# An LSTM and graph kernel: the last two quads of the last chunk in pairs, eight idle products for eleven, and new orders on every engine

### What does this kernel compute?

```python
def gnn(x, adj):                                   # x [128 batch, 128 time, 128 features], adj [128, 128]
    h = relu(einsum('ts,bsh->bth', adj, x @ Wg0 + bg0))
    h = relu(einsum('ts,bsh->bth', adj, h @ Wg1 + bg1))
    for p in (1, 2, 3, 4):                         # level p: an LSTM over each window of p time steps
        windows = h cut into T // p windows of p steps
        h[:, last step of each window, :] = last LSTM state of the window
    return h

def mix(x, adj):                                   # three weights; diagonal, upper and lower part of adj
    return diag(adj) @ (x @ W[0]) + triu(adj, 1) @ (x @ W[1]) + tril(adj, -1) @ (x @ W[2]) + bias

x = layernorm(x + gnn(x, adj))
x = layernorm(x + mix(x, adj))
```

### What does the change do?

Eight idle products are made in place of eleven. The lists of SyncE, TensorE, ScalarE, VectorE and GpSimd are rewritten from the first chunk to the last, with other banks on TensorE. Of chunk 7's last layer the quad from sequence 12 is now the third and the one from 8 the last, and both are taken in pairs; before, the quad from 8 came third and whole and that from 12 last in pairs. The helpers can now cut the units of level 4 in two for chunks listed in HALVED, and HALVED is empty. Of the lists the diff shows the start and the end.

```diff
@@ -12,10 +12,13 @@
 BANK = 512
 WSCALE = 64.0
 EPS = 1e-5
-WARM_UP = 11
+WARM_UP = 8
 GSLOTS = 2
 GI, GF, GG, GO = range(4)
 GATE_NAMES = "ifgo"
+HALVED = ()
+FINAL = ("430", "432", "433")
+
 
 
 
...
-        st/5.88 st/6.08 st/6.88 st/7.04 st/7.44 st/7.84 st/7.c2 st/7.e2
+        st/5.88 st/6.08 st/6.88 st/7.44 st/7.04 st/7.c2 st/7.e2 st/7.a2 st/7.82
...
-        x/0.100:670 gh/1.0:45 gz/1.1:23 x/0.102:167 gy/1.0:45 x/0.101:023 x/0.103:167 gh/1.1:23 gk/1.0:45 gz/2.0:23
-        x/0.200:016 x/1.100:745 x/1.101:023 x/0.201:167 x/0.210:4052 r/0.210 x/0.211:1367 r/0.211 x/0.300:405
...
-        a/5.84:7 w/6.1:6 w/6.0:5 w/6.2:4 w/6.3:3 a/5.c4:7 w/6.7:2 w/6.4:6 x/7.430:0153 r/7.430 w/6.5:4 w/6.6:7
-        a/6.04:5 w/6.b:3 w/6.9:4 w/6.8:5 w/6.a:6 a/6.44:2 w/6.d:7 w/6.c:0 w/6.f:1 w/6.e:6 a/6.84:2 w/7.3:3 w/7.0:7
-        w/7.2:0 w/7.1:1 a/6.c4:2 w/7.6:6 w/7.7:4 w/7.4:5 w/7.5:7 a/7.04:2 w/7.a:3 w/7.b:1 w/7.9:0 w/7.8:2 a/7.44:6
-        w/7.d:7 w/7.c:4 w/7.e:5 w/7.f:3 a/7.84:6 a/7.c2:2 a/7.e2:3
+        x/0.100:670 gh/1.0:45 gz/1.1:23 x/0.102:167 x/0.101:045 x/0.103:230 gy/1.0:45 gh/1.1:67 wp/.:1 gk/1.0:45
+        gz/2.0:23 x/0.200:067 gy/1.1:01 x/1.100:645 x/1.101:723 x/0.210:0164 r/0.210 x/0.201:572 gh/2.0:01 gk/1.1:45
...
+        r/7.420 w/5.9:2 w/5.a:0 a/5.c4:1 w/6.7:4 w/6.4:2 w/6.5:5 w/6.6:6 a/5.84:7 x/7.430:0135 r/7.430 w/6.1:2
+        w/6.0:4 w/6.2:3 w/6.3:5 a/6.44:7 w/6.d:6 w/6.c:4 w/6.f:2 w/6.e:5 a/6.04:3 w/6.b:0 w/6.8:1 w/6.9:4 w/6.a:5
+        a/6.c4:7 w/7.6:6 w/7.7:4 w/7.4:1 w/7.5:5 a/6.84:7 w/7.2:0 w/7.3:6 w/7.0:4 w/7.1:7 a/7.44:1 w/7.d:5 w/7.c:6
+        w/7.e:2 w/7.f:3 a/7.04:4 w/7.9:7 w/7.a:0 w/7.b:1 w/7.8:6 a/7.c2:3 a/7.e2:2 a/7.a2:5 a/7.82:4
     """,
...
-        ev/6.2 sq/6.4 sq/6.7 act/7.430g act/7.430i act/7.430f act/7.430o sq/6.5 sq/6.6 th/7.430 ev/6.5 ev/6.4 ev/6.7
-        ev/6.6 sq/6.b sq/6.8 sq/6.a sq/6.9 ev/6.a sq/6.d ev/6.9 ev/6.8 ev/6.b sq/6.c sq/6.f sq/6.e ev/6.d ev/6.c
-        ev/6.f ev/6.e sq/7.0 sq/7.3 sq/7.1 sq/7.2 ev/7.0 ev/7.1 ev/7.3 ev/7.2 sq/7.6 sq/7.7 sq/7.4 sq/7.5 ev/7.6
-        ev/7.7 ev/7.4 ev/7.5 sq/7.b sq/7.a sq/7.9 sq/7.8 ev/7.a ev/7.b ev/7.8 ev/7.9 sq/7.d sq/7.c sq/7.f sq/7.e
-        ev/7.d ev/7.c ev/7.f ev/7.e
...
+        ev/5.9 ev/5.8 ev/5.a ev/5.b sq/6.4 sq/6.5 sq/6.7 sq/6.6 ev/6.5 ev/6.4 ev/6.7 ev/6.6 act/7.430g act/7.430i
+        act/7.430f act/7.430o sq/6.1 sq/6.0 th/7.430 sq/6.2 sq/6.3 ev/6.0 ev/6.1 ev/6.3 ev/6.2 sq/6.d sq/6.c sq/6.f
+        sq/6.e ev/6.d ev/6.c ev/6.f ev/6.e sq/6.b sq/6.8 sq/6.9 sq/6.a ev/6.9 ev/6.8 ev/6.a ev/6.b sq/7.7 sq/7.6
+        sq/7.4 sq/7.5 ev/7.6 ev/7.7 ev/7.4 ev/7.5 sq/7.3 sq/7.2 sq/7.0 sq/7.1 ev/7.3 ev/7.2 ev/7.0 ev/7.1 sq/7.c
+        sq/7.d sq/7.e sq/7.f ev/7.d ev/7.c ev/7.f ev/7.e sq/7.b sq/7.a sq/7.8 sq/7.9 ev/7.a ev/7.b ev/7.8 ev/7.9
...
-        ig/7.430 fc/7.430 c/7.430 o/5.c4 h/7.430 vv/6.04 u/7.84 ss/6.04 rr/6.44 uh/7.84 u/7.04 ul/7.84 vv/6.44
-        uh/7.04 ss/6.44 ul/7.04 o/6.04 u/7.44 rr/6.84 uh/7.44 o/6.44 ul/7.44 vv/6.84 u/7.c4 rr/6.c4 ss/6.84 uh/7.c4
-        vv/6.c4 ul/7.c4 ss/6.c4 o/6.84 rr/7.04 o/6.c4 vv/7.04 ss/7.04 rr/7.44 o/7.04 vv/7.44 ss/7.44 rr/7.84 o/7.44
-        vv/7.84 ss/7.84 rr/7.c2 vv/7.c2 rr/7.e2 ss/7.c2 o/7.84 vv/7.e2 ss/7.e2 o/7.c2 o/7.e2
...
+        rr/5.84 h/7.420 vv/5.84 ss/5.84 o/5.c4 rr/6.44 o/5.84 ig/7.430 fc/7.430 c/7.430 h/7.430 u/7.84 u/7.04
+        vv/6.44 uh/7.04 rr/6.04 ul/7.04 ss/6.44 u/7.44 vv/6.04 o/6.44 rr/6.c4 ss/6.04 uh/7.44 uh/7.84 ul/7.44
+        ul/7.84 vv/6.c4 o/6.04 ss/6.c4 rr/6.84 u/7.c4 uh/7.c4 vv/6.84 ul/7.c4 o/6.c4 rr/7.44 ss/6.84 vv/7.44 ss/7.44
+        o/6.84 rr/7.04 o/7.44 vv/7.04 ss/7.04 rr/7.c2 rr/7.e2 o/7.04 vv/7.c2 ss/7.c2 vv/7.e2 ss/7.e2 rr/7.a2 o/7.c2
+        vv/7.a2 rr/7.82 ss/7.a2 o/7.e2 vv/7.82 ss/7.82 o/7.a2 o/7.82
...
-        rb/7.44 ra/7.c2 ra/7.e2 rb/7.84 rb/7.c2 rb/7.e2
...
+        rb/6.44 ra/6.82 ra/6.a2 rb/6.04 ra/7.62 ra/7.42 rb/6.c4 ra/7.22 ra/7.02 rb/6.84 rb/7.44 ra/7.c2 ra/7.e2
+        rb/7.04 ra/7.a2 ra/7.82 rb/7.c2 rb/7.e2 rb/7.a2 rb/7.82
...
-        return {"h_new": 1} if what == "430" else {"h_done": 1}
+        return {"h_new": 1} if what in FINAL else {"h_done": 1}
...
+def units_of(chunk):
+
+    if chunk in HALVED:
+        return [unit for unit in UNITS if unit[0] != "4"] + [f"4{s}{u}" for s in range(4) for u in (2, 3)]
+    return UNITS
+
+
+def in_halves(what):
+
+    return what[0] == "1" or what[0] == "4" and what[2] in "23"
+
+
 def slot_of(what):
 
-    return UNITS.index(what) % 2
+    return int(what[2]) % 2 if what[0] == "4" and in_halves(what) else UNITS.index(what) % 2
 
 
 def cell_of(what):
...
-    k = UNITS.index(what)
-    for j in range(k - 1, -1, -1):
-        if same(UNITS[j]) == same(what):
-            return chunk, UNITS[j]
-    for j in range(len(UNITS) - 1, -1, -1):
-        if same(UNITS[j]) == same(what):
-            return chunk - STREAMS, UNITS[j]
+    mine = units_of(chunk)
+    for unit in reversed(mine[:mine.index(what)]):
+        if same(unit) == same(what):
+            return chunk, unit
+    for unit in reversed(units_of(chunk - STREAMS)):
+        if same(unit) == same(what):
+            return chunk - STREAMS, unit
 
...
-                    x_hi, x_lo = (shaped(a[c % STREAMS][u], what) for a in (prev_hi, prev_lo))
+                    x_hi, x_lo = (shaped(a[c % STREAMS][u % 2], what) for a in (prev_hi, prev_lo))
```

More of the change, by code:

```diff
@@ L46 @@
[L46 to L50, removed]
@@ new lines @@
+        x/1.103:567 x/0.311:3420 x/0.320:5167 r/0.311 r/0.320 x/1.200:342 x/1.201:501 x/0.321:6374 r/0.321
+        x/1.210:5021 r/1.210 x/0.400:637 x/1.211:4502 r/1.211 x/1.300:163 x/0.410:7450 r/0.410 x/1.301:216
+        x/1.310:3745 r/1.310 x/0.420:0216 x/1.311:3745 r/1.311 r/0.420 x/1.320:3745 r/1.320 x/1.321:0216 r/1.321
+        x/0.430:3745 r/0.430 x/1.400:021 x/2.101:637 x/2.100:450 gh/2.1:23 gz/3.0:45 x/1.410:1670 r/1.410 gy/2.1:23
+        w/0.5:4 w/0.4:5 w/0.6:1 w/0.7:0 gk/2.1:23 x/1.420:6745 r/1.420 x/2.102:102 x/2.103:367 w/0.2:2 w/0.0:3
@@ new lines @@
+        w/0.1:4 x/1.430:5106 r/1.430 x/2.201:743 x/2.200:510 gh/3.0:67 gz/3.1:45 w/0.3:3 a/0.44:1 w/0.f:0 gy/3.0:67
+        w/0.d:1 w/0.c:3 w/0.e:2 gk/3.0:67 gh/3.1:45 a/0.04:3 gz/4.0:01 x/3.100:267 w/0.8:3 x/2.211:2645 r/2.211
+        x/3.101:701 w/0.b:2 w/0.a:0 x/2.210:6457 r/2.210 gy/3.1:01 gh/4.0:45 w/0.9:2 gk/3.1:01 gz/4.1:45 x/2.301:673
+        a/0.c4:2 x/2.300:601 x/3.103:734 x/2.311:5260 r/2.311 x/2.310:1734 r/2.310 w/1.6:5 x/3.201:260 x/2.321:1734
+        r/2.321 x/2.320:2601 r/2.320 w/1.5:7 x/3.102:342 x/3.211:6013 r/3.211 x/2.400:426 x/3.200:013 w/1.7:4
@@ new lines @@
+        w/1.4:2 a/0.84:6 x/2.410:0134 r/2.410 x/3.210:6725 w/1.3:3 w/1.2:4 gy/4.0:01 r/3.210 x/2.420:4301 r/2.420
+        x/3.301:672 x/3.300:543 gk/4.0:67 x/2.430:0125 x/3.311:4367 r/3.311 r/2.430 x/3.310:4367 r/3.310
+        x/3.321:0125 r/3.321 x/4.100:436 x/4.101:701 w/1.0:2 w/1.1:3 gh/4.1:67 gz/5.0:01 x/3.320:5432 r/3.320
+        gy/4.1:67 gh/5.0:01 a/1.04:5 w/1.9:4 gk/4.1:01 gz/5.1:67 w/1.8:5 w/1.b:3 x/4.103:201 x/4.102:672 x/3.400:450
+        w/1.a:6 a/1.44:1 w/1.d:7 w/1.e:2 w/1.f:0 w/1.c:1 x/4.201:456 a/1.84:3 x/3.410:4567 r/3.410 w/2.0:1 w/2.1:0
@@ new lines @@
+        x/4.200:324 x/4.211:5673 x/3.420:0124 r/3.420 r/4.211 gy/5.0:45 gh/5.1:67 x/3.430:0123 r/3.430 gk/5.0:01
+        gz/6.0:23 gy/5.1:67 x/4.210:4501 gk/5.1:67 r/4.210 x/5.100:234 x/5.101:675 x/5.102:012 x/4.301:367
+        x/4.300:450 x/5.103:316 w/2.3:7 w/2.2:3 a/1.c4:4 x/4.311:5201 x/4.310:6347 r/4.311 r/4.310 w/2.7:5
+        x/5.200:206 w/2.6:1 x/4.321:3472 r/4.321 x/4.320:0615 r/4.320 x/5.210:3472 r/5.210 x/4.400:061 w/2.4:7
+        x/5.201:534 w/2.5:2 a/2.04:6 x/5.300:015 x/4.410:3426 r/4.410 w/2.b:7 w/2.9:3 x/5.211:0154 r/5.211
@@ new lines @@
+        x/6.103:627 x/6.102:016 w/3.c:2 gy/7.0:01 gh/7.1:67 w/3.f:2 w/3.e:3 x/6.201:450 gk/7.0:67 gy/7.1:23
+        x/6.200:145 x/7.101:067 gk/7.1:45 x/7.100:123 a/3.84:0 x/6.211:6712 r/6.211 w/4.1:3 w/4.3:4 w/4.2:5 w/4.0:2
+        x/7.103:067 x/7.102:153 a/3.c4:4 x/6.210:2105 w/4.4:3 w/4.7:4 w/4.6:6 r/6.210 x/7.201:721 x/7.200:640
+        w/4.5:7 a/4.04:5 w/4.9:2 w/4.8:6 w/4.b:1 w/4.a:3 a/4.44:7 x/6.301:450 x/6.300:624 w/4.c:5 w/4.e:7
+        x/7.211:3162 r/7.211 x/6.310:4031 r/6.310 x/6.311:6240 r/6.311 w/4.d:3 w/4.f:1 x/7.210:6240 r/7.210
@@ new lines @@
+        act/0.103o ek/1.0 ez/2.0 act/0.200g act/0.200i act/0.200o th/0.200 act/1.100g act/1.100i act/1.100o th/0.103
+        act/1.101g th/1.100 act/1.101i act/1.101o act/0.210g th/1.101 act/0.210i act/0.210f act/0.201g act/0.210o
+        act/0.201i act/0.201o th/0.210 th/0.201 ek/1.1 ez/2.1 act/0.300g act/0.300i act/0.300o th/0.300 act/0.211g
+        act/0.211i act/0.211f act/0.211o th/0.211 act/0.310g act/0.310i act/0.310f act/0.310o ek/2.0 th/0.310
+        act/0.301g act/0.301i act/1.102g act/0.301o th/0.301 act/1.102i act/1.103g act/1.102o act/1.103i th/1.102
@@ new lines @@
+        act/1.103o th/1.103 act/0.311g act/0.311i act/0.311f act/0.320g act/0.311o act/0.320i th/0.311 act/0.320f
```

(123 more changed lines are left out.)

253 lines of the change are left out of this document (54 added, 199 removed).

### Where does the old version spend its time?

How to read it: one execution, slowest core, us unless ns; L and a number is a source line. 1 busy time by engine, 2 the same in 40 slices (tenths; PEclk the granted TensorE clock), 3 DMA queues, 4 the chain that set the end, 5 groups by cost and what they waited for, 6 DMA issues and landing times.

```text
span 723.7 us, 10638 instructions
## 1 busy us (share of the span) xinstructions
PE 707.5 (98%) x3773; PEld 457.7 (63%) x3773; DVE 605.4 (84%) x1203; ACT 540.3 (75%) x1200; POOL 101.0 (14%) x109
## 2 busy tenths in 40 slices
...
DMA packets 8693, 28.29 MB, mean 39 GB/s; under 512 B 1216, under 2 KB 2368, under 8 KB 7616
## 3 DMA queue, kind: packets, MB, share of 16 engines
...
## 4 chain that ended last, share of the span: by engine, by line
PE 84%; DVE 5%; ACT 5%; POOL 2%; issue 1%; DMA 1%; POOLq 0%; SPq 0%; ACTq 0%; DVEq 0%
PE ps L1117 13%; PE ps L1118 13%; PE ps L1119 13%; PE ps L1091 9%; PE ps L1133 7%; PE ps L1131 7%; PE ps L1132 7%; PE ps L1156 3%; PE ps L1144 3%; PE ps L1157 3%; PE ps L1146 3%; PE ps L1145 2%; POOL rstd L624 2%; ACT room L719 2%; ACT room L721 1%
## 5 line engine op out<-in xcount | busy, mean ns | idle before, releaser
L686 ACT ACTIVATE gate<-ps,gate_bias 128x512 f32<-128x512 f32 (+1 forms) x504 | 294.0, 641 | 58.2 <-PE ps L1133 41.7
L1117 PE MATMUL ps<-h_hi,wih_hi 128*128 128x512 f16 (+1 forms) x408 | 142.1, 348 | 0.2 <-ACT room L721 0.2
L1118 PE MATMUL ps<-h_lo,wih_hi 128*128 128x512 f16 (+1 forms) x408 | 141.8, 348 | 0.0
L1119 PE MATMUL ps<-h_hi,wih_lo 128*128 128x512 f16 (+1 forms) x408 | 141.8, 348 | 0.0
L624 POOL TENSOR_TENSOR rstd<-ssq,minus_half 128x2 f32<-128x2 f32 x64 | 59.3, 950 | 497.3 <-ACT junk_act L703 497.2
L695 ACT ACTIVATE gate<-cell 128x512 f32<-128x512 f32 (+1 forms) x144 | 83.9, 586 | 52.6 <-DVE cell L877 44.7
L1131 PE MATMUL ps<-prev_hi,whh_hi 128*128 128x512 f16 (+1 forms) x288 | 99.8, 347 | 0.0
L1132 PE MATMUL ps<-prev_lo,whh_hi 128*128 128x512 f16 (+1 forms) x288 | 99.8, 347 | 0.0
L1133 PE MATMUL ps<-prev_hi,whh_lo 128*128 128x512 f16 (+1 forms) x288 | 99.8, 347 | 0.0
L719 ACT ACTIVATE room<-ps,rstd 128x384 f32<-128x384 f32 x128 | 76.1, 594 | 16.9 <-POOL rstd L624 16.5
L1117 PEld LDWEIGHTS ps<-h_hi,wih_hi 128*128 128x128 f16 x408 | 39.9, 98 | 40.2 <-issue 6.8
...
## 6 DMA issues: line engine op xcount, KB each, us to landing
...
room<-w_ih SPq DMA_DIRECT2D x4, 256.0 KB, 4.5
room<-w_hh SPq DMA_DIRECT2D x3, 256.0 KB, 5.6
out<-v SPq DMA_DIRECT2D x3, 256.0 KB, 2.0
xg<-x SPq DMA_DIRECT2D x2, 256.0 KB, 3.1
...
```

The costliest lines, as they stand in the source:

```text
L686: nc.scalar.activation(gate[c % STREAMS][slot_of(unit)][:, g, 0:w], ps[:, BANKS["x", c, unit][j], 0:w], ACT.Tanh if g == GG else ACT.Sigmo ...
L1117: nc.tensor.matmul(o, w_hi[:, g, :], x_hi, start=True, stop=False)
L1118: nc.tensor.matmul(o, w_hi[:, g, :], x_lo, start=False, stop=False)
L1119: last = nc.tensor.matmul(o, w_lo[:, g, :], x_hi, start=False, stop=s == 0)
```

### What were the times without the change?

| what | value |
|---|---|
| median time | 725.46 us |
| time of the profiled execution | 725.43 us, span 723.7 us |
| TensorE busy | 98% of the span, 3773 products |
| VectorE busy | 605.4 us, 84% |
| ScalarE busy | 540.3 us, 75% |
| GpSimd busy | 101.0 us, 14% |
| chain that ended last | TensorE 84%, VectorE 5%, ScalarE 5%, GpSimd 2% |

### What was expected?

TensorE was taken to bound the kernel, busy 707.5 of 723.7 us, leaving some 16 us idle. Warm-up, tail and middle summed: 725.5 - 0.7 - 0.8 - 0.8 = 723.2 us, 8 in 10 between 719.5 and 726.8 us.

### Did it help?

Faster: a run takes 0.55% less time than it did.

The kernel after takes 721.54 us (median of 8 runs, 721.04 to 723.9) against 725.34 us for the kernel before in the same runs, 3.8 us less by the medians. The ratio is 0.9945, with a 95% interval of 0.9933 to 0.9957. Run again beside other kernels, unchanged, its ratio was 0.9966 (0.9951 to 0.9981): by the two ratios the gain is 4.0 and 2.5 us, and it is clear of zero both times.

The account below looks back on a forecast made before the run.

Parts of the forecast that it names:

- The middle: TensorE's listed waits outside the tail, about 6 us in all: a new order may win 0.8 us of these.
- The tail: End of the kernel, where TensorE waits for ScalarE's evictions: last LSTM product moves two channel products ahead, counted as 0.8 us.
- The tail's loop: ScalarE's sums of squares, GpSimd's rstd and ScalarE's evictions, one quad each 5.00 us: the new orders keep it.
- The cut into pairs: Third chunk-7 quad, at the end: cutting one more quad into pairs does not shorten the last pair's sequence through to store.
- The warm-up: Idle products at the start: three fewer free TensorE 1.33 us sooner; at best 1.2 us can be won, 0.7 us counted.
- The way to slower: Rewritten order makes two new waits of 1.7 us and wins only the warm-up: 728.2 us; slower by over 0.2% 0.21.

### Why was the prediction right, and which terms were off?

**The main cause** is the rewritten order of work, not the shorter warm-up and not the cut into pairs. With eleven idle products and a whole quad put back, so that only the lists are new, the kernel keeps a ratio of 0.9957 (0.9937 to 0.9977) to the kernel before, beside 0.9966 (0.9951 to 0.9981) for the whole change on the same chip. In the profiled executions the new order alone brings ScalarE to the gates of the last LSTM unit 3.10 us sooner (676.42 against 679.52 us), and the whole change 4.07 us sooner (675.45 us); what follows takes 44.16 us before, 43.53 us with the lists alone and 43.85 us with the whole change.

**What bounds the kernel: right.** The forecast was that TensorE bounds it until the tail and that only its idle time can be won. With 14 idle products of 3.0 us added in the middle of the kernel after, the last LSTM unit came 3.03 us later and the span grew by 2.8 us; TensorE's busy time fell by only 0.7 us with the change, and its idle time by 3.7 us.

**The direction and the time: right; the size right within what the runs tell.** Forecast were 723.2 us, a gain of 2.3 us. Measured were 721.54 us, a gain of 3.8 us; run again, the same kernel gained 2.5 us by its ratio, with 1.4 to 3.6 us in the interval, and the profiled executions differ by 4.4 us. So the forecast is too small by the first run and by the traces, and not by the second. That the time lies in the range says little: 719.5 to 726.8 us also holds the time before, and faster by over 0.2% had a chance of 0.52 only. Term by term, by the traces:

- The middle, forecast 0.8 us: waits of TensorE from 100 to 660 us fell from 1.4 us in four waits to none, so this term was about half of what it should have been. The forecast granted only a part of the listed waits; the new order removed all that lay there, and nothing there gave them back. (One of the four, 0.2 us at 153.72 us, stands behind an rstd that took 2.50 us on GpSimd in that execution, and may be chance.)
- The tail, forecast 0.8 us: too small. Two channel products of 0.64 us each moved behind the last LSTM unit, 1.28 us of TensorE's time ahead of it, and the forecast put them and all else in the tail at 0.8 us. Put back ahead in the new lists, they delayed that unit by 3.03 us and the end by 1.55 us. But 1.38 us of the delay was a wait for a bank that the kernel before did not have there, so what the two products' place is worth at the end is not shown beyond "at most 1.55 us". Another 0.77 us fell between that unit and rstd of the sixth-last quad: before, GpSimd ran an rstd of the other kind (1.46 us, from 687.46 us) just when ScalarE's sums were done and ScalarE waited 1.42 us; after, it took the one that ScalarE needs first, and the wait was 0.82 us. With the lists alone this wait is 0.83 us. What each of these is worth alone was read from the traces and not tried.
- The tail's loop, forecast to stay: right. Five loops of ScalarE's sums, GpSimd's rstd and ScalarE's evictions took 24.55 us before and 24.59 us after.
- The cut into pairs, forecast not to shorten the end: wrong by the traces, though it hardly counts in the sum. Where TensorE's clock held, the stretch from rstd of the last quad to the end took 10.24 us before, 10.31 us twice with the new lists and the quad whole, and 9.81 and 9.83 us with it in pairs: 0.5 us shorter. In the profiled execution of the kernel after the clock did not hold, and it took 10.66 us.
- The warm-up, forecast 0.7 us: three idle products fewer are worth more than that, and the new lists need nearly all of it. The forecast had eleven of them end near 5.5 us; its row makes it 6.1 us (1.24 + 4.87), and the first product on x began at 5.90 us before and at 4.72 us after. The kernel after starts its first graph product on weights at 10.62 us and the lists with eleven idle products at 11.49 us, 0.87 us apart, and 0.97 us lie between them at the last LSTM unit. Against the kernel before, which starts that product at 10.73 us, only 0.11 us is left, because with the new lists TensorE waits 1.50 us there for VectorE's wg_lo. The times do not show the term: with eleven idle products alone put back the ratio was 0.9964 (0.9952 to 0.9976), not to be told from 0.9966.

**What was given back, and not foreseen:** in the profiled execution of the kernel after the last stretch grew by 0.42 us. TensorE's last products ran at half the clock, as the timeline of TensorE's last products after shows, and the windows under it, whose last numbers are the granted clock, the DMA share and GB/s:

```profile
711.19 0.70 PE L1173 MATMUL ps<-room,adj 128*128 128x256 f32 x2 [1.94 <-ACT room L737]
...
712.74 1.08 PE L1173 MATMUL ps<-room,adj 128*128 128x256 f32 x2 [0.42 <-ACT room L737]
713.62 1.06 PE L1174 MATMUL ps<-room,adj 128*128 128x256 f32 x2
```

```profile
710.00:712.00 2.00, 0.81 (x4) 0.68 (x4) 1.53 (x7) 2.00 (x7) 1.53 (x3) 1.00 0.28 104
712.00:714.00 2.00, 1.58 (x5) 1.07 (x4) 1.58 (x7) 0.60 (x2) 0.32 (x1) 0.72 0.19 66
714.00:716.00 2.00, 0.68 (x2) 0.00 (x0) 1.25 (x6) 0.00 (x0) 0.72 (x2) 0.50 0.19 66
```

TensorE had waited 1.94 us, and the granted clock went from 1.00 to 0.72 and then 0.50, the lower level of 1.2 GHz. The products of the last pair took 1.94 us together (712.74 to 714.68 us), against 1.10 us with the lists alone, where the clock was still whole (714.01 to 715.11 us): 0.84 us on the path to the end, twice what the stretch lost in all. The Trainium skill says in TensorE: Matmul & The Clock Gate, Part 1, that the throttled state is the default and that activity releases it; the trace agrees, with 1.08 us for the first two of these products after the waits against 0.67 us.

This fall is no fixed price of the change. When the same kernel was profiled again, TensorE waited as long, and the clock held:

```profile
714.79 0.70 PE L1173 MATMUL ps<-room,adj 128*128 128x256 f32 x2 [1.95 <-ACT room L737]
...
716.35 0.67 PE L1173 MATMUL ps<-room,adj 128*128 128x256 f32 x2 [0.42 <-ACT room L737]
```

```profile
716.00:718.00 2.00, 1.10 (x4) 0.68 (x4) 1.97 (x9) 0.20 (x1) 0.72 (x1) 1.00 0.19 66
```

Of the five profiled executions with the third quad in pairs the clock fell during the last products in three and held in two; what decides it was not found.

**The way to slower** that was named, two new waits of 1.7 us on TensorE made by the new order, did not come: the one long wait that is new is the 1.50 us for wg_lo at the start. With the lists alone it is 1.76 us and that product starts 0.76 us later than before (11.49 against 10.73 us); the shorter warm-up brings 0.87 us back.

**Open:** of the 4.07 us up to the last LSTM unit, TensorE's idle time accounts for about 1.6 us (6.2 to 4.6 us), the moved products for 1.28 us, and the first steps for about 0.75 us (the idle products take 1.28 us less, the first products on x 0.53 us more); some 0.5 us is not assigned. Which of the many changed places in the lists removed which wait was not tried one by one.
